# A fused state-space scan and mixture-of-experts kernel: expert fills one by one, preparation and turned rows in C's PSUM bank, b2 as one float32 row

### What is the reference?

```python
x = L0_attn_x                                  # (16, 1024, 256) float32
xn = layernorm(x)
# state-space part: state (256 channels x 32) per batch, along 1024 steps
dt = softplus(xn @ dt_w.T + dt_b); A = -exp(log_A)
b = xn @ B_w.T + B_b;  c = xn @ C_w.T + C_b
h = exp(A * dt_t) * h + (dt_t * xn_t) * b_t    # for each time step t
y = sum_n(h * c_t) + D_skip * xn_t
# experts: E = 8, top 2, capacity 4096 rows an expert, H = 1024
gates, idx = top2(softmax(xn @ wg)), normalised; rows over capacity dropped
h1 = relu(disp @ w1[e] + b1[e]); o = h1 @ w2[e] + b2[e]
return x + y + sum_k(gate_k * o[idx_k])
```

### What was edited?

`b2` is loaded as one float32 row on one partition, where it was loaded on three and split by GpSimd into three bf16 parts at the start; the bias matmul takes the float32 row. GpSimd now zeroes two buffers that VectorE zeroed. The four first loads of x are issued ahead of the constants. The preparation's matmuls (z, b, c), the transposed rows of the experts and the logarithm now go to bank 6, in turns with c; bank 7 keeps the expert matmuls. The expert output is filled and evacuated in two halves, and TensorE, ScalarE, GpSimd and the sync engine have their lists reordered to match.

```diff
-        b2_p = sb("b2_p", [3, E * D], BF16)
+        b2_row = sb("b2_row", [1, E * D])
...
-        b2_f = xnt[0:3, 0].rearrange("p k t -> p (k t)")
-        b2_r = xnt[0:3, 1].rearrange("p k t -> p (k t)")
-        b2_q = hc[0:3, 0:4].rearrange("p a t -> p (a t)").bitcast(BF16)[:, 0:E * D]
-        b2_t = hc[0:3, 0:4].rearrange("p a t -> p (a t)").bitcast(BF16)[:, E * D:2 * E * D]
...
-        zl = sb("zl", [P, KD, Q])
...
-        z_ps = m_ps[:, 0, :]
-        bc_ps = m_ps[0:2 * N, 1, 0:Q]
+        z_ps = bank[:, 6, 0:KD * Q]
+        bc_ps = bank[0:2 * N, 6, KD * Q:(KD + 1) * Q]
+        zl_ps = bank[:, 6, KD * Q:2 * KD * Q].rearrange("p (k t) -> p k t", k=KD)
+        turn_ps = bank[:, 6, :].rearrange("p (k s) -> p k s", s=SL)
...
-            load_x(0, 0)
+            for r in range(U):
+                load_x(r, r)
             for dst, src in ((ident, ident_d), (upper, upper_d), (emin, emin_d), (iota, iota_d),
                              (tokval, tokval_d), (rsum, rsum_d), (dskip, d_skip),
                              (wg_sb, wg.rearrange("(k p) e -> p k e", p=P))):
                 sp.dma_start(dst[:], src).then_inc(consts_in, 16)
-            for r in range(1, U):
-                load_x(r, r)
             for dst, src in ((a_neg, log_a), (dtw, dt_wt.rearrange("(k p) e -> p k e", p=P)), (dtb, dt_b),
                              (bcw, bc_wt.rearrange("(k p) e -> p k e", p=P)), (bcb, bc_b),
-                             (b1_sb, b1_t), (b2_f, b2.partition_broadcast(3))):
-                sp.dma_start(dst if dst is b2_f else dst[:], src).then_inc(weights_in, 16)
+                             (b1_sb, b1_t), (b2_row, b2.partition_broadcast(1))):
+                sp.dma_start(dst[:], src).then_inc(weights_in, 16)
...
-                    store_dt(NG + 1 + st, seq1 % 2, q1)
-                    store_dtx(NG + 1 + st, seq1 % 2, q1)
                     next_b(0)
                     if last:
                         next_dtx(0)
+                    store_dt(NG + 1 + st, seq1 % 2, q1)
+                    if last:
                         next_dtx(1)
+                    store_dtx(NG + 1 + st, seq1 % 2, q1)
...
-                        mm = turn(m_ps[:, kk, j * P:(j + 1) * P], xg[:, buf, j, kk * P:(kk + 1) * P], True)
-                mm.then_inc(fill_done, 1)
+                        mm = turn(turn_ps[:, kk, j * P:(j + 1) * P], xg[:, buf, j, kk * P:(kk + 1) * P], True)
...
-            pe.wait_ge(bcv_done, NG + 2)
+            pe.wait_ge(dt_done, NG + 3)
...
-                    def moe_down():
-                        pe.wait_ge(w2_in, 16 * (e + 1))
-                        free(FD)
-                        for j in range(SJ):
-                            for c in range(HC):
-                                pe.matmul(m_ps[:, j, :], ht[:, c, j * P:(j + 1) * P], w2_sb[:, c, :],
-                                          start=(c == 0), stop=False)
-                            mm = pe.matmul(m_ps[:, j, :], ones3[:], b2_p[:, bass.ds(e * D, D)],
-                                           start=False, stop=True)
-                        mm.then_inc(fill_done, 1)
+                    def moe_down(j):
+                        if j == 0:
+                            pe.wait_ge(w2_in, 16 * (e + 1))
+                        free(FD + j)
+                        for c in range(HC):
+                            pe.matmul(m_ps[:, j, :], ht[:, c, j * P:(j + 1) * P], w2_sb[:, c, :],
+                                      start=(c == 0), stop=False)
+                        pe.matmul(m_ps[:, j, :], ones[0:1, :], b2_row[:, bass.ds(e * D, D)],
+                                  start=False, stop=True).then_inc(fill_done, 1)
...
+                        pe.wait_ge(hc_done, st * 4 + 3)
+                        settle(pe)
                         prep_z(par, q)
-                        prep_bc(par, q).then_inc(fill_done, 1)
+                        prep_bc(par, q).then_inc(prep_filled, 1)
...
                     moe_up(1)
                     quad(0)
                     moe_up(2)
+                    if ng == 0:
+                        y_turned(0)
+                    prepare()
                     moe_up(3)
                     if ng == 0:
-                        y_turned(0)
+                        skip(0)
                     quad(1)
-                    prepare()
+                    pe.wait_ge(xg_in, 16 * SJ * (st + 2))
+                    pe.wait_ge(hc_done, st * 4 + 4)
+                    turn_slots((s + 1) % 2)
                     if ng == 0:
-                        skip(0)
                         y_turned(1)
-                    moe_down()
+                    moe_down(0)
                     quad(2)
                     if ng == 0:
                         skip(1)
-                    pe.wait_ge(xg_in, 16 * SJ * (st + 2))
-                    free(FT)
-                    turn_slots((s + 1) % 2)
+                    moe_down(1)
                     quad(3)
             for th in range(2):
...
-                act.activation(zl[:], ze[:], ACT.Ln, bias=1.0).then_inc(l_done, 1)
+                act.activation(zl_ps, ze[:], ACT.Ln, bias=1.0).then_inc(l_done, 1)
...
-            def slots_in(value):
-                act.wait_ge(fill_done, value)
-                act.activation(xgt[:].rearrange("p k s -> p (k s)"), bank[:, 7, :], ACT.Copy).then_inc(evac_done, 1)
+            def slots_in(turned):
+                act.wait_ge(xgt_filled, turned)
+                act.activation(xgt[:], turn_ps, ACT.Copy).then_inc(xgt_done, 1)
+                act.wait_ge(xgt_done, turned)
...
                 act.wait_ge(dt_in[k], 16 * R)
                 decay(k, k)
+            slots_in(1)
             act.wait_ge(c_in[1], 16 * R)
             act.activation(c_ps, c_sb[:, 1, 0:HALF], ACT.Copy).then_inc(c_ready, 1)
-            slots_in(1)
...
+                        act.wait_ge(prep_filled, p + 1)
+                        evac_z(p).then_inc(v_done, 1)
+                        evac_bc(p).then_inc(bcv_done, 1)
+                        act.wait_ge(bcv_done, p + 1)
+
+                    def down_out(j):
+                        if j == 0:
+                            act.wait_ge(o_scattered, 16 * SJ * (st + 1))
+                            act.wait_ge(gate_ready, st + 2)
+                        filled(FD + j)
+                        act.activation(o_sb[:, s % 2, j, :], m_ps[:, j, :], ACT.Copy,
+                                       scale=gate[:, j:j + 1]).then_inc(evac_done, 1)
...
-                            act.wait_ge(hc_done, 4 * st + 5)
+                            act.wait_ge(dt_done, p + 2)
...
                         tk, ts = (k + 2) % NG, s + (k + 2) // NG
                         tng, tgh = ts % HPB, ts // HPB % 2
+                        if k == 3:
+                            prep_out()
+                            c_copy(2)
                         if tng == 0 and tk < GPP:
                             act.wait_ge(dt_in[tk], 16 * R * (2 * b + ts // HPB + 1))
                         act.wait_ge(scan_done, st * NG + k + 1 + SCAN0)
@@ -880,34 +885,33 @@
                             gates_in()
                         if k == 1:
                             up_out(1)
+                            if ng == 0:
+                                y_down(0, 4 * st + 1 + NSUM0)
                         if k == 2:
                             up_out(2)
-                            c_copy(2)
-                            if ng == 0:
-                                y_down(0, 4 * st + 1 + NSUM0)
-                        if k == 3:
-                            up_out(3)
                             if ng == 0:
                                 if gh == 1:
                                     act.wait_ge(y_out, 16 * 2 * (b + 1))
                                 y_up(0, 1 - gh, 2 * hf + 1)
                             lay_gather()
                         if k == 4:
-                            prep_out()
+                            up_out(3)
                             if ng == 0:
                                 y_down(1, 4 * st + 2 + NSUM0)
-                            act.wait_ge(evac_done, st * FS + FZ + 3)
+                            slots_in(st + 2)
+                            act.wait_ge(v_done, p + 1)
                             softplus(p)
                             c_copy(3)
                         if k == 5:
                             if ng == 0:
                                 y_up(1, 1 - gh, 2 * hf + 2)
                         if k == 6:
-                            down_out()
-                            c_copy(0)
+                            down_out(0)
+                            act.wait_ge(hc_done, 4 * st + 5)
                             log_part(p)
                         if k == 7:
-                            slots_in(st * FS + FT + 2)
+                            c_copy(0)
+                            down_out(1)
                             lay_scatter()
             act.wait_ge(hc_done, 4 * STEPS + 2)
...
```

(55 more changed lines are left out.)

### Where does the old version spend its time?

The page is one execution under the profiler, slowest core; times in us unless marked ns, Lnnn a source line. Parts: engine busy times, 40 slices in busy tenths (PEclk is TensorE's granted clock), DMA queues, the critical chain, the costliest instruction groups (busy, mean ns, idle before and its releaser), DMA issues.

```text
span 4294.8 us, 70066 instructions
## 1 busy us (share of the span) xinstructions
PE 3274.5 (76%) x16292; PEld 2115.6 (49%) x16292; DVE 3802.4 (89%) x2503; ACT 2523.5 (59%) x4779; POOL 3295.6 (77%) x1730
## 2 busy tenths in 40 slices
PE   6787777777777777777777777777777777777776
PEld 3375445444544445444544445445544454545453
DVE  8797998889898989989888988889888988888987
ACT  2313666656666666656665666656666666666665
POOL 3004888888888888888888888888888888888886
PEclk8898999999999999999999999999999999999999
DMA  7964555465656655565656655565656655575566
GB/s 238 342 113 112 146 147 138 123 160 141 150 142 160 151 141 133 132 161 141 150 141 160 149 137 132 129 162 149 144 147 153 153 129 129 135 170 139 147 148 146
DMA packets 382796, 646.25 MB, mean 150 GB/s; under 512 B 86719, under 2 KB 258883, under 8 KB 382083
## 3 DMA queue, kind: packets, MB, share of 16 engines
q1 hardware_dynamic: 289462, 539.06, 46.1%
q0 software_dynamic: 67776, 85.24, 12.7%
q10 hardware_dynamic: 25104, 16.91, 1.7%
HBM read 515.69 MB, written 142.80 MB: 153 GB/s over the span
## 4 chain that ended last, share of the span: by engine, by line
PE 38%; issue 19%; ACT 11%; DVE 10%; SPq 9%; DMA 6%; POOL 4%; ACTq 1%; DVEq 1%; POOLq 0%
PE bank L639 16%; PE bank L630 12%; SPq L335 6%; DVE h L1210 5%; ACT ht L816 4%; DMA dt<-dt_rows 3%; SPq L323 3%; PE bank L578 3%; PE bank L538 3%; DVE hc L1199 2%; POOL u L1015 2%; DMA w_sb<-w 2%; PE bank L545 1%; POOL out_rows L975 1%; ACT bank L843 1%
## 5 line engine op out<-in xcount | busy, mean ns | idle before, releaser
L1015 POOL TENSOR_TENSOR u<-dtx,b_sb 128x1024 f32<-128x1024 f32 x1024 | 2482.3, 2433 | 363.0 <-DVE h L1210 321.0
L1210 DVE TENSOR_TENSOR_SCAN h<-bank,u 128x1024 f32<-128x1024 f32 x1024 | 2298.1, 2272 | 40.7 <-ACT bank L776 21.9
L630 PE MATMUL bank<-xgt,w_sb 128*128 128x256 f32 x4096 | 1084.4, 411 | 689.8 <-ACT ht L816 491.6
L776 ACT ACTIVATE bank<-dt,a_neg 128x1024 f32<-128x1024 f32 x1026 | 1146.0, 1117 | 616.8 <-DVE h L1210 480.0
L630 PEld LDWEIGHTS bank<-xgt,w_sb 128*128 128x128 f32 x4096 | 783.7, 201 | 1117.2 <-issue 1020.5
L1199 DVE TENSOR_TENSOR hc<-h,bank 128x2048 f32<-128x2048 f32 x514 | 1161.7, 2260 | 44.7 <-ACT bank L843 42.5
L639 PE MATMUL bank<-w_sb,ht 128*128 128x256 f32 x4096 | 946.5, 384 | 116.6 <-ACT bcv L745 116.6
L639 PEld LDWEIGHTS bank<-w_sb,ht 128*128 128x128 f32 x4096 | 757.2, 190 | 244.9 <-issue 137.0
L816 ACT ACTIVATE ht<-bank,b_sb 128x256 f32<-128x256 f32 x1024 | 424.0, 464 | 222.7 <-PE bank L630 209.3
L590 PE MATMUL bank<-hc,rsum 128*32 128x512 f32 x4112 | 551.8, 609 | 1.9 <-DVE hc L1199 1.9
L975 POOL DMA_INDIRECT out_rows<-o_sb,sidx x258 | 415.6, 1611 | 57.2 <-issue 39.2
(11 more groups left out here) (111 smaller groups left out, 1868.8 us busy)
## 6 DMA issues: line engine op xcount, KB each, us to landing
b_sb<-bc_rows SPq DMA_DIRECT2D x1032, 128.0 KB
c_sb<-bc_rows SPq DMA_DIRECT2D x1032, 128.0 KB
dt<-dt_rows SPq DMA_DIRECT2D x528, 128.0 KB
dtx<-dtx_rows SPq DMA_DIRECT2D x528, 128.0 KB
w_sb<-w SPq DMA_DIRECT2D x18, 1024.0 KB, 11.4
dt_rows<-dt_n SPq DMA_DIRECT2D x137, 128.0 KB
dtx_rows<-dtx_n SPq DMA_DIRECT2D x137, 128.0 KB
out_rows<-y_sb POOLq DMA_DIRECT2D x34, 512.0 KB
```

The lines of the kernel that those rows point to most:

```text
L630: mm = pe.matmul(m_ps[:, c, :], w1_sb[:, kk, ch * P:(ch + 1) * P], xgt[:, kk, :], start=(kk == 0), stop=(kk == KD - 1))
L776: act.activation(a_ps[k % 2], dt[:, k % GPP, :], ACT.Exp, scale=a_neg[:, col:col + 1]).then_inc(a_ready, 1)
L1015: pool.tensor_tensor(u[:, k % UB, :], dtx[:, gp, :], b_sb[:, j, :], ALU.mult).then_inc(u_ready, 1)
L1210: dve.tensor_tensor_scan(h[:, k, :], a_ps[k % 2], u[:, k % UB, :], 0.0, ALU.mult, ALU.add).then_inc(scan_done, 1)
```

### What were the times without the change?

| | before |
|---|---|
| time, median of 3 (lowest to highest) | 4293.46 us (4292.68 to 4299.51) |
| profiled execution: time, span | 4296.45 us, 4294.8 us |
| VectorE busy | 3802.4 us (89%) |
| GpSimd busy | 3295.6 us (77%) |
| TensorE busy | 3274.5 us (76%) |
| ScalarE busy | 2523.5 us (59%) |
| VectorE scans, 1024 of them | 2298.1 us, mean 2272 ns |
| VectorE products with c, 514 of them | 1161.7 us, mean 2260 ns |
| GpSimd `u`, 1024 of them | 2482.3 us, mean 2433 ns |
| VectorE busy in the 1000 us from 2000 us on | 897.77 us |
| GpSimd busy in the same 1000 us | 834.70 us |
| DMA share, 40 to 160 us and 2000 to 3000 us | 0.96, 0.59 |

### What was expected?

The prediction took VectorE to set the loop's pace, busy 898 of 1000 us and mostly otherwise waiting for the logarithm. Sum: 4293 - 317 + 50 - 25, about 4001, rounded to 4005 us; range 3930 to 4110 us.

### Did it help?

Faster: a run takes 6.6% less time than it did.

The changed kernel took 4011.45 us, the median of four executions (4005.6 to 4013.47), against 4293.07 us for the kernel before in four (4289.14 to 4299.51). The ratio is 0.934, with a 95% interval of 0.9324 to 0.9357: 6.6% faster.

What follows compares the result with a forecast made beforehand.

Steps and rivals of the forecast that it cites:

- largest term: In the loop: nearly all of VectorE's 316.6 us of waits for the logarithm goes, entered as 317 us.
- the logarithm would end about 1.5 us early: In the loop: after the change ScalarE finishes the logarithm about 1.5 us before VectorE asks for it.
- One reading: In a loop step before: VectorE had already ended its last scan when the expert output's evacuation began at 2023.81 us.
- The reason that it gave for part of it: ScalarE needs only the output's first half for the logarithm; that half's matmuls no longer wait behind the preparation's evacuation.
- The new tight place: Bank 6, preparation between c's second and third product: just fits mostly; 2 to 3 us in y-turning and loop-restart steps, some 50 us.
- the 42.5 us of before would stay: In the loop: VectorE's 42.5 us of waits for c remain, since most follow a weight load.
- The start: Before the loop: GpSimd's three-part split goes; about 31 us lost beside it, of which perhaps 25 come back.
- the 92%: In the loop: GpSimd, busy 835 of 1000 us, rises to about 92% and should keep its lead.

### Why was the prediction right, and where it was not?

The prediction said 4005 us, in a range of 3930 to 4110 us, and 4011.45 us was measured. Its largest term and its direction were right. Two other steps missed in opposite directions, by 83 and 60 us, so part of the closeness is luck.

**The cause: the logarithm, and the memory of its result.** In the kernel before, ScalarE computed the logarithm that `dt_n` needs only after it had evacuated both halves of the expert output; VectorE, the busiest engine, idled 316.6 us in the loop for it (from 500 us on). Moved ahead of that evacuation in the otherwise unchanged kernel, this one instruction took the time from 4290.81 to 4124.22 us. With its result in PSUM as well the time was 4055.28 us, and the loop was 243.7 us shorter, of the 255.7 us that the whole change takes from it. With everything else of the change kept, the logarithm's result in SBUF and the logarithm put behind the second half's evacuation, the time was 4386.3 us, 325 us above the same kernel with the logarithm early. That is the main cause, from both sides. The prediction's term of 317 us was right: in the waits of VectorE, 329.6 us became 12.6 us. Its forecast that the logarithm would end about 1.5 us early was right too, with 1.7 us in the trace. One reading was off: the scan that had ended before the output's evacuation began was the seventh of the step, and the eighth follows `dt_n`; the term doesn't depend on it.

**The reason that it gave for part of it was not needed.** The prediction said that the logarithm now needs only the first half, whose matmuls no longer wait behind the preparation. That is how the changed kernel is laid out, but the logarithm depends on neither half; it had only stood behind them in ScalarE's list. The halves, the new fills, the reordered lists and the turned rows in bank 6, with the dearer bias product among them, added on top of the two edits to the logarithm, account for the loop's remaining 12 us net.

**A term was missing: `dt_n` itself.** The prediction took its 0.84 us as given. But most of that was a wait: in the kernel before, 95 of the loop's `dt_n` took over 0.45 us, every one was called for while a `u` ran, and every one ended 0.28 or 0.29 us behind that `u` (or behind the second of a pair). With one input in PSUM it took 0.40 us, 114.7 us in all before and 54.9 us after. Put back into SBUF in the changed kernel, the logarithm's result cost 49 us (4060.83 us), with `dt_n` at 125.3 us. With both inputs in SBUF `dt_n` does not run beside GpSimd's `u`: in one step it was called for at 2023.79 us, during a pair of `u` that ended at 2026.91 us, and ended at 2027.21 us; in another step, called for between two `u`, it took 0.39 us. With an input in PSUM it took 0.40 us at 2009.47 us, in the middle of three `u` from 2007.96 to 2014.95 us. The Trainium skill, SBUF — State Buffer, "Who interferes with whom", says that a VectorE instruction with two SBUF inputs contends with a GpSimd instruction that reads SBUF, and that with at most one such input, outside the 2-port modes, it does not. By that rule the change of memory alone frees `dt_n`, and these traces agree. With the logarithm moved alone the gain was held down by the same thing: `dt_n` rose there to 198.1 us.

**The new tight place, 50 us expected, 133 us measured: bank 6 was sized about right, and dt's load was left out.** VectorE's waits for c rose from 42.5 to 175.2 us. Sorted by what ScalarE had waited for just ahead of its copy of c, they are 113.0 us (32 waits) behind a decay that waits for the load of dt, 43.7 us (27 waits) behind the preparation in steps that also turn y, 13.9 us (7 waits) behind expert matmuls that follow a weight load, and 4.6 us in short waits of 0.17 us, as plain steps have them. So bank 6's gap holds the preparation in plain steps, as forecast, and costs 1.6 us on average where y is turned, not 2 to 3. The forecast that the 42.5 us of before would stay, mostly behind weight loads, did not hold either: 19.9 us of them stood there. The 113.0 us are the step that the prediction put at nothing. They fall in the steps that reload dt: there the first copy of c now stands in ScalarE's list behind a decay that waits for DMA. The timeline of the changed kernel has such a step, then the wait behind the weight load, and then one behind the preparation:

```profile
2176.40 1.12 ACT L775 ACTIVATE bank<-dt,a_neg 128x1024 f32<-128x1024 f32 x1 [6.33 <-DMA dt<-dt_rows]
2177.46 0.58 ACT L845 ACTIVATE bank<-c_sb 128x512 f32<-128x512 f32 x1
...
2178.16 2.29 DVE L1183 TENSOR_TENSOR hc<-h,bank 128x2048 f32<-128x2048 f32 x1 [3.80 <-ACT bank L845]
...
2183.93 3.75 PE L627 MATMUL bank<-xgt,w_sb 128*128 128x256 f32 x8 [9.28 <-DMA w_sb<-w]
...
2187.95 0.84 ACT L817 ACTIVATE ht<-bank,b_sb 128x256 f32<-128x256 f32 x2 [4.29 <-PE bank L627]
...
2189.31 2.29 DVE L1183 TENSOR_TENSOR hc<-h,bank 128x2048 f32<-128x2048 f32 x1 [3.26 <-ACT bank L845]
...
2196.14 1.06 PE L534 MATMUL bank<-xnt,dtw 128*128 x8
...
2197.82 0.63 ACT L739 ACTIVATE zv<-bank,dtb 128x128 f32<-128x128 f32 x2 [0.31 <-PE bank L541]
...
2199.58 2.29 DVE L1183 TENSOR_TENSOR hc<-h,bank 128x2048 f32<-128x2048 f32 x1 [1.64 <-ACT bank L845]
```

ScalarE's own waits for dt's load, over the whole trace, in four kernels: before; before with the logarithm early and in PSUM; the changed kernel; and the changed kernel with the logarithm's result in SBUF and computed last.

```profile
ACT bank L776 <- DMA dt<-dt_rows: 82.9, 50, 9.8
ACT bank L776 <- DMA dt<-dt_rows: 69.2, 51, 9.0
ACT bank L775 <- DMA dt<-dt_rows: 247.3, 63, 9.1
ACT bank L776 <- DMA dt<-dt_rows: 272.1, 62, 9.8
```

The speed of the loop isn't the reason: the second has a loop within 12 us of the changed kernel's and waits the least, and the fourth is the slowest of all at 4386.3 us and waits the most. The wait comes with the rest of the change, its reordered lists and fills. With the copy of c put back ahead of that decay (logarithm's result in SBUF) the waits for c fell from 164.2 to 74.7 us, but those for the decays rose from 24.1 to 76.3 us, and the time fell by 18 us only. Which part of the reordering makes dt late, and how much an earlier reload would give, wasn't tried.

**The start: 25 us expected, 28.4 us measured.** The split of b2 on GpSimd was the cause, as forecast: with the b2 part alone in the kernel before, the loop began 25.8 us earlier. Four normalisations had taken 13.85 us instead of 1.38 us beside it. What the prediction left out is the price of the float32 bias product, 0.69 us instead of 0.28 us. With the b2 part alone the loop grew by 52.3 us and the kernel took 4313.9 us, slower than before; in the changed kernel one such product and the first half's evacuation still stand ahead of the logarithm, but it ends 1.7 us before VectorE asks for it.

**The sum.** Over the whole trace the rows give 317.0 us less wait for the logarithm, 59.8 us less `dt_n`, 132.7 us more wait for c and 8.7 us more for the decays, together 235.4 us less; with 28.4 us at the start that is 263.8 of the 284.1 us. The other 20 us are not attributed. GpSimd kept its lead, as forecast, at 897 of 1000 us; the 92% was too high for the forecast's own time, since 835 us times 4293/4005 is 895 us.

### What carries over to other kernels?

When the busiest engine waits for a short result, look at what the producer's list puts ahead of it before changing buffers or banks: here one moved instruction gave more than half of the gain, and the large reordering around it 12 us of the loop, net. Then look at the durations of the busiest engine's own instructions as well as at its waits: one whose time varies from 0.4 to over 3 us with what GpSimd is doing is waiting where no wait is shown, and moving one of its inputs to PSUM can free it. Sort the waits that are left by what the producer itself had waited for: one row named the copy of c for 175.2 us, and 113.0 us of them stood behind the load of dt. And price a part of a change by the chain it stands in: the same bias product cost the loop 52 us while VectorE waited behind it.

### What did the runs show of the hardware?

A VectorE instruction with both inputs in SBUF, called for in the first of two `u` that GpSimd ran back to back, did not run between them: 3.42 us beside a pair that ended 0.30 us before it, and 3.08 us in another kernel beside a pair that ended 0.29 us before it. The work itself takes 0.39 us, so it ran only when the second had ended. The longest such `dt_n`, 46 of 3 us or more in the kernel with the logarithm moved alone, are what took its mean to 1435 ns. With an input in PSUM, in the changed kernel, 30 of the loop's `dt_n` were called for while a `u` ran, and none took over 0.44 us.

The normalisations at the start (one SBUF tensor each) stretched too: three groups of four took 11.18, 13.85 and 10.20 us beside GpSimd's split on 3 partitions, and 1.38 us each in the kernel without the split. The rows don't show by what means.

A float32 bias product of one row (128x256) took TensorE 0.69 us in two instructions, where the bf16 product of three rows took 0.28 us in one.
